# Layer 0's gated inner layer on one core: Silu on ScalarE and one VectorE product per tile, in place of Tanh and two products

**Profile.** How to read it: one execution, slowest core, us unless ns; L and a number is a source line. 1 busy time by engine, 2 the same in 40 slices (tenths; PEclk the granted TensorE clock), 3 DMA queues, 4 the chain that set the end, 5 groups by cost and what they waited for, 6 DMA issues and landing times. The chain is left out here.

```text
span 1790.6 us, 24103 instructions
## 1 busy us (share of the span) xinstructions
PE 1335.9 (75%) x9090; PEld 1049.7 (59%) x9090; DVE 1200.5 (67%) x1116; ACT 695.5 (39%) x1381; POOL 620.9 (35%) x471
## 2 busy tenths in 40 slices
PE   5526587686866768587788227789998989898886
PEld 1114476565755657476667215576767676777565
DVE  4549999898897989979983444454545555463532
ACT  2156254463634636454423121324242333333241
POOL 0015144544545455443632212142423232323112
PEclk8758688897978989788898567899999999999897
DMA  9331111012111201121000472616161616243310
GB/s 378 120 119 48 59 66 59 31 48 72 64 59 49 86 30 48 59 77 47 30 1 18 145 156 57 132 56 131 50 122 54 119 52 124 74 87 98 64 38 18
DMA packets 62026, 140.79 MB, mean 79 GB/s; under 512 B 14416, under 2 KB 32336, under 8 KB 53776
## 3 DMA queue, kind: packets, MB, share of 16 engines
q1 hardware_dynamic: 61968, 140.00, 27.5%
HBM read 113.76 MB, written 25.69 MB: 78 GB/s over the span
## 5 line engine op out<-in xcount | busy, mean ns | idle before, releaser
L759 PE MATMUL ys<-l_w,l_ident 128*128 128x256 f32 x1024 | 272.0, 426 | 94.1 <-DVE l_w L703 94.1
L759 PEld LDWEIGHTS ys<-l_w,l_ident 128*128 128x128 f32 x1024 | 221.7, 219 | 140.0 <-DVE l_w L703 100.8
L697 DVE TENSOR_TENSOR_SCAN l_w<-l_dA,l_w 128x2048 f32<-128x2048 f32 x64 | 286.3, 4473 | 1.7 <-ACT l_dA L552 0.9
L552 ACT ACTIVATE l_dA<-l_dt,l_A 128x255 f32<-128x255 f32 x512 | 210.9, 499 | 64.5 <-DVE l_dt L684 60.5
L776 PE MATMUL gu<-l_h2h,w 128*128 128x256 f32 (+1 forms) x704 | 196.0, 312 | 42.3 <-DVE l_hh L726 35.6
L504 POOL TENSOR_TENSOR l_hhl<-l_hh,l_hhh 128x256 fp32r<-128x256 f32 (+1 forms) x88 | 149.3, 1702 | 213.1 <-ACT l_hhh L567 213.0
L776 PE MATMUL gu<-l_h2l,w 128*128 128x256 f32 (+1 forms) x704 | 187.7, 300 | 0.0
L776 PEld LDWEIGHTS gu<-l_h2h,w 128*128 128x128 f32 (+1 forms) x704 | 144.2, 205 | 53.1 <-DVE l_hh L726 42.0
L670 DVE TENSOR_TENSOR l_w<-l_dtx,l_Bb 128x2048 f32<-128x2048 f32 x64 | 174.0, 2719 | 0.0
L1343 DVE TENSOR_REDUCE l_nm<-l_bank 128x6 f32<-128x768 f32 x128 | 118.0, 952 | 72.7 <-PE l_bank L1438 72.4
L703 DVE TENSOR_TENSOR l_w<-l_w,l_Cb 128x2048 f32<-128x2048 f32 x64 | 159.6, 2494 | 0.0
(11 more groups left out here) (194 smaller groups left out, 2972.3 us busy)
## 6 DMA issues: line engine op xcount, KB each, us to landing
l_Bb<-s_bc SPq DMA_DIRECT2D x16, 1024.0 KB, 4.8
l_Cb<-s_bc SPq DMA_DIRECT2D x16, 1024.0 KB, 6.9
wm<-in_wmod SPq DMA_DIRECT2D x6, 2048.0 KB, 13.5
l_Qs<-s_qk SPq DMA_DIRECT2D x96, 128.0 KB, 5.1
l_Ks<-s_qk SPq DMA_DIRECT2D x96, 128.0 KB, 7.2
raw<-in_w SPq DMA_DIRECT2D x8, 1024.0 KB, 13.0
s_qk<-l_rph SPq DMA_DIRECT2D x32, 256.0 KB, 2.2
s_qk<-l_rpl SPq DMA_DIRECT2D x32, 256.0 KB, 2.5
```

What stands on the lines that cost most here:

```text
L552: ins = act.activation(dA[:, s, n, 1:T], dt[:, k, 1:T], ACT.Exp, scale=A[:, k, h * NH + n:h * NH + n + 1])
L697: dve.tensor_tensor_scan(ws, dA[:, i % DR].rearrange("p n t -> p (n t)"), ws, 0.0, ALU.mult, ALU.add).then_inc(scanned.sem, 1)
L759: ins = pe.matmul(ys[:, k], ident[:], w[:, s, n], start=(h == 0 and k % 2 == 0 and n == 0), stop=(h == HALF - 1 and k % 2 == 1 and n == NH ...
```

**Timings so far.**

- median of three executions: 1790.38 us
- the profiled execution, its own time: 1792.41 us
- span in its trace: 1790.6 us
- mean granted TensorE clock: 0.858
- TensorE matmul busy: 1335.9 us (75%)
- VectorE busy: 1200.5 us (67%)
- ScalarE busy: 695.5 us (39%)
- GpSimd busy: 620.9 us (35%)
- layer 0, 220 to 310 us: VectorE / TensorE / ScalarE busy: 87.24 / 69.48 / 50.07 of 90 us
- layer 0, 400 to 490 us: VectorE / TensorE / ScalarE busy: 78.82 / 64.06 / 45.88 of 90 us
- from 900 us on (end of layer 0, layer 1): VectorE / TensorE / ScalarE busy: 431.03 / 725.02 / 274.54 of 890 us

**Task.**

```python
def _L0_ffn_ref(x, Wg, Wu, Wd, ag, au, ad):
    gate = jnp.einsum('bsh,ih->bsi', x, Wg) * ag
    up = jnp.einsum('bsh,ih->bsi', x, Wu) * au
    h = jax.nn.silu(gate) * up
    out = jnp.einsum('bsi,hi->bsh', h, Wd) * ad
    return out
...
    h = _layernorm(x, axis=-1) * (1 + cb) + sb
    x = x + gb * _L0_ffn_ref(h, ...)
```

**Modification.** ScalarE applies Silu instead of Tanh to the scaled gate, VectorE's first product of each tile and its signal go, and with them the two instructions that halved the scales. Exp and Tanh followed one another without a table load; a Silu between two groups of Exp brings a load of ScalarE's table each way. The tiles of a chunk are put together behind `after`: tiles 1, 3, 5, 7 and 8 move from before the decays and the C product of their chunk to behind them.

```diff
@@ -366,7 +366,6 @@
         gu_ps = S("gu_ps", MI, ahead=MI)
         sg_ready = S("sg_ready", MI)
-        q_ready = S("q_ready", MI)
         hh_ready = S("hh_ready", MI, ahead=GR)
@@ -379,7 +378,7 @@
         late = MI - 2
-        tiles_of = [([], []), ([], []), ([], [0]), ([1], [2]), ([3], [4]), ([5], [6]), ([7], []), ([8], [])]
+        tiles_of = [([], []), ([], []), ([], [0]), ([], [1, 2]), ([], [3, 4]), ([], [5, 6]), ([], [7]), ([], [8])]
@@ -627,7 +626,7 @@
                     wait(act, gu_ps, b, i + 1)
                     wait(act, hh_ready, b, max(i + 1 - GR, 0))
-                    act.activation(sg[0:r, s], gu[0:r, s, 0, :], ACT.Tanh, scale=ag(i, r)
+                    act.activation(sg[0:r, s], gu[0:r, s, 0, :], ACT.Silu, scale=ag(i, r)
                                    ).then_inc(sg_ready.sem, 1)
@@ -642,12 +641,6 @@
-
-            a0, a1 = vecs[:, 2 * KT:2 * KT + MI], vecs[:, 2 * KT + MI:2 * KT + 2 * MI]
-            dve.tensor_scalar(a0, a0, 0.5, None, ALU.mult).then_inc(set_up.sem, 1)
-            dve.wait_ge(set_up.sem, 5)
-            dve.tensor_tensor(a1, a1, a0, ALU.mult).then_inc(set_up.sem, 1)
-            dve.wait_ge(set_up.sem, 6)
@@ -719,9 +712,6 @@
                     wait(dve, sg_ready, b, i + 1)
-                    dve.scalar_tensor_tensor(sg[0:r, s], sg[0:r, s], 1.0, gu[0:r, s, 0, :],
-                                             ALU.add, ALU.mult).then_inc(q_ready.sem, 1)
-                    wait(dve, q_ready, b, i + 1)
                     wait(dve, down, b, max(i + 1 - HR, 0))
                     dve.scalar_tensor_tensor(hh[0:r, i % HR], gu[0:r, s, 1, :], au(i, r), sg[0:r, s],
                                              ALU.mult, ALU.mult).then_inc(hh_ready.sem, 1)
```

**Effect.** Slower: a run takes 2.1% more time than it did.

The changed kernel took 1829.78 us (median of four, 1827.14 to 1832.45) against 1792.49 us of before in the same comparison: a ratio of 1.0208, 95% interval 1.0186 to 1.023, about 37 us slower. I had forecast slower, but 1804 us.

A forecast was written before the change was run, and what follows sets the result against it. VectorE was taken to set the pace, with ScalarE's order, not its amount of work, as the limit. Net +2.6 us in each of seven bodies (+18 us) and -5 us in the last sample gave +13 us: 1804 us, range 1780 to 1826.

The forecast's parts named there:

- The step on chunk 3: Between hT's end and tile 1, two loads, the decays and Silu make the next scan 2.6 us later per sample.
- The step on chunks 4 and 5: ScalarE also has softplus and logarithm; four to five more loads make tiles 5 and 6 an estimated 2 us late.
- The small terms: Somewhat under 1 us lost at tiles waiting for second-norm features; some 1.8 us saved in tiles 7 to 10.
- The removed product: One VectorE product per tile, 0.42 us in 88 tiles, goes: at most 37 us saved.
- the forecast's case for a faster kernel: Loads hide behind VectorE except in chunk 3: 7 x 2.5 us and 5 us less, about 1768 us; faster 0.16.
- The number of loads: About 15 table loads added on ScalarE per sample, 1.28 us each, 19 us per sample, mostly fitting its idle time.
- The last sample: Each tile is a chain with no decays between; 0.44 us goes from each of eleven: -5 us.

**Why the prediction was right in its direction and wrong in its size.**

The forecast was 1804 us, slower; measured were 1829.8 us, a ratio of 1.0208, just above the range of 1780 to 1826 us. It expected the loss rightly as delays of the tiles for which VectorE waits, but costed them on ScalarE alone, put nothing down for the new order on TensorE, and came to a third of the loss. The direction holds with either cause alone: the new order alone took 1822.6 us, the loads alone in the old order with one product 1820.8 us, against 1794.7 us.

Layer 0 handles each sample in one body of eight chunks, 0 to 7, and each chunk has one scan on VectorE; the chunk's time below is from its scan's start to the next one's. The inner layer's tiles, 0 to 10, stand between these scans in seven bodies, and by themselves for the last sample. Times of a chunk are means of samples 3 to 6 where nothing else is said.

**The main cause.** There are two, the new order of the tiles and the added table loads, and together they outweigh what the removed product gives. Split up: the product left out, in the old order and with no loads, gave 17 us (ratio 0.9903). The new order on top of that cost 32 us (to 1.0084). The added loads on top of both cost 22 us (to 1.0208). The sum is 37 us, the measured loss. The new order alone, with Tanh and both products, took 1822.6 us against 1794.7 us. The parts don't simply add: with Silu in the old order the kernel took 1820.8 us, so the loads cost 39 us there, and the order only 15 us where the loads are. The intervals leave each of these parts uncertain by 6 to 11 us. In the traces layer 0's last output product starts at 986.1 us before, at 972.0 us with the product left out, at 1003.5 us with the new order on top and at 1020.1 us with the loads on top, so the parts are -14.0, +31.5 and +16.6 us there.

The order's loss lies in chunk 4, which went from 10.6 to 16.2 us in the changed kernel, by 33.7 us in all seven bodies; it took 15.9 us with no added loads. The loads' loss lies elsewhere: with the order new in both kernels they lengthened chunks 5, 2 and 1 by 13.8, 9.2 and 5.7 us over the seven bodies, chunk 4 by nothing (-0.5 us), and shortened chunk 3 by 12.1 us.

**The step on chunk 3: right in one body, wrong in sign in the sum.** The prediction took 2.6 us more per body there: hT's end (ScalarE's writing of the next sample's features), a load, the decays, a load, Silu. That sequence is just what the trace after shows (584.20 to 590.11 us). But chunk 3 went from 15.0 to 11.2 us, as the start of the sequence moved: counted from the scan of chunk 2, hT began after 27.3 us before (565.66 - 538.33, in one body) and after 22.1 us in the changed kernel (582.25 - 560.12), 5 us sooner. The prediction held this start fixed. The reason is GpSimd. Its two steps that hT waits for, before:

```profile
557.26 4.30 POOL L520 TENSOR_TENSOR l_gD<-l_vecs,l_colB 128x4 f32<-128x4 f32 x1 [8.57 <-DMA l_colB<-s_cols]
561.63 3.86 POOL L523 TENSOR_TENSOR l_yt<-l_hT,l_gD 128x1024 f32<-128x1024 f32 x1
```

and after:

```profile
579.90 0.20 POOL L519 TENSOR_TENSOR l_gD<-l_vecs,l_colB 128x4 f32<-128x4 f32 x1 [8.66 <-DMA l_colB<-s_cols]
580.19 1.90 POOL L522 TENSOR_TENSOR l_yt<-l_hT,l_gD 128x1024 f32<-128x1024 f32 x1
```

Before, VectorE's scan ran from 557.15 to 561.56, and the 4-element step took until exactly then. After, the load ahead of tile 0 held VectorE back until 580.65, GpSimd was first, and the scan took 5.71 us. Without the loads, in the new order, chunk 3 took 15.1 us: the 4 us come from the loads, by way of GpSimd. The Trainium skill (SBUF — State Buffer, "Who interferes with whom") states that the port pair that VectorE and GpSimd share is an exclusive lock, and that a VectorE instruction with two SBUF inputs contends with a GpSimd instruction that reads SBUF; the 4.30 us and the 5.71 us agree with it.

In sample 2 of the changed kernel GpSimd's first step began 0.81 us behind the scan (352.05 against 351.24) and took 3.61 us, again until the scan's end. There the forecast's sequence came out as written, and chunk 3 grew from 15.5 to 17.9 us, 2.4 us against the forecast 2.6. ScalarE's start of hT and VectorE's wait for tile 1 in that body:

```profile
359.76 1.93 ACT L579 ACTIVATE l_hT<-tp,l_colA 128x256 f32<-128x256 f32 x4 [9.04 <-POOL l_yt L522]
```

```profile
368.11 0.48 DVE L716 SCALAR_TENSOR_TENSOR l_hh<-gu,l_vecs,l_sg 128x256 f32<-128x256 f32 x1 [6.38 <-ACT l_sg L629]
```

In samples 3 to 6 of the changed kernel GpSimd was first each time, by 0.4 to 0.9 us; in samples 1 and 7 chunk 3 stayed as it was. Over the seven bodies it gave 12.9 us back, where the forecast added 2.6 us to each. So less than 1 us either way decided whether chunk 3 gained or lost.

**The step on chunks 4 and 5: the one that failed the forecast, right in sign, a third of the size.** It allowed 2 us per body for ScalarE's extra loads beside the softplus. Measured were +5.6 us in chunk 4 and +1.3 us in chunk 5, 40.8 us over the seven bodies. The miss is that ScalarE's list alone was costed, and that the order on TensorE was put at nothing. The same list also moved gate and up of tile 4 behind a chunk's state sums on TensorE, and tile 1 behind the decays and the C product, for which TensorE then idles. With TensorE alone put back into the old order chunk 4 fell from 15.9 to 12.5 us; with tile 1 alone put back, to 12.9 us. Chunk 5's part is the loads': 9.5 us without them in the new order, 11.8 us with them.

TensorE's clock adds a little to it. In the new order without loads TensorE idled 7.54 us ahead of tile 3's gate and up, the granted clock from 582 to 588 us was 0.50, the lower of its two levels, and gate and up with the down projection behind them took 5.4 us; in the old order without loads the idle time was 4.36 us, the granted clock from 564 to 575 us was 0.83, and the same work took 4.3 us. By these two bodies an estimated 1 us of chunk 4's 5.4 us goes by the clock; the clock was not varied by itself.

**The small terms.** For the load ahead of tile 0, where the next tiles wait for the features of the second norm, somewhat under 1 us per body was taken; chunk 2, where it stands, grew by 1.7 us, and by 8.1 us over the seven bodies. Against this 1.8 us per body were to be saved in tiles 7 to 10; their chunks 6, 7, 0 and 1 gave 0.9 us in samples 3 to 6, and over all seven bodies they lost 1.3 us, as chunk 1 grew in two of them.

**The removed product: roughly right.** At most 37 us of VectorE's work goes, and the forecast's case for a faster kernel took 22 us of it as gained; 17 us were measured with the product left out alone. VectorE's busy time fell only by 21.3 us, as the scans took 13.4 us more.

**The number of loads: rather high.** About 15 per sample were expected, 88 in all were added, 113 us of ScalarE. The Trainium skill (ScalarE: Activation LUTs, "What ACT_TABLE_LOAD costs") gives 1283 ns for a load, which the rows confirm, and a drain of 1380 ns with it. No such drain shows here: the activation before ended at 584.18, the load began at 584.20, and the next activation at 585.50. The measurement decides; a switch is 1.3 us.

**The last sample: wrong.** The prediction took 0.44 us off each of eleven tiles, 5 us. From the fourth tile on the spacing stayed 2.85 us in both kernels; 16 multiplications for gate and up and 4 for the down projection on TensorE, 16 x 0.12 + 4 x 0.23 us, are 2.8 us, so TensorE sets it. From the last scan's start to the last output product 63.9 us became 60.9 us, so 3 us were saved, ahead of these tiles and not in their spacing. With the 37.0 us that the last scan starts later (922.2 to 959.2 us; forecast 18 us) and 2.4 us more behind layer 0 this makes the 36.3 us of the two traces.

**What stays open.** In two of the seven bodies (the second and the last) chunk 1 grew by 3 us, from 9.8 to 12.7 and from 13.1 to 16.0 us, as the scan waited for decays that come behind two loads. It stayed at 9.8 and 13.1 us in the kernels without added loads, in either order, so it is the loads'; the wait itself was read from the trace. Of the order's 32 us, TensorE put back alone gave 14 us and tile 1 put back alone 8 us in the timed runs, though layer 0 ended 19.4 and 18.7 us sooner in their traces; behind layer 0 the traces differ by up to 16 us, which was not explained. Why the loads cost 39 us in the old order and 22 us in the new one was not tried; in the old order they lengthened chunk 5 by 26.5 us over the seven bodies, in the new one by 13.8 us.

**What to carry to other kernels.**

A cheaper instruction on the busiest engine pays only where nothing is put ahead of what that engine waits for: here 17 us were gained and 54 us spent. When one list orders the work on all engines, moving an item moves it on each of them, so the new order has to be walked through on every engine, TensorE's queue too, and not only on the one for which it was made. A function from another table set is to be costed at the place of each switch (1.3 us twice around every group), by what waits behind it there, and not by the engine's idle share: ScalarE was 39% busy and the loads still cost 22 to 39 us.

**What the runs showed of the hardware.**

A GpSimd operation on 128 x 4 elements took 0.20 us alone and 4.30 us when it was issued 0.11 us after a VectorE scan had begun; it ended with the scan. It did so in all five bodies of the kernel before in which it began during the scan of chunk 3, taking 2.22 to 4.30 us. The other way round, a scan that began while GpSimd worked on 128 x 1024 elements took 5.71 us instead of 4.41. That made chunk 3 shorter by 4 us in a kernel whose VectorE came later to it. In one body of the kernel before, GpSimd began 0.17 us ahead of the scan (665.69 against 665.86), its small step took 0.20 us, and chunk 3 took 13.3 us where the bodies beside it took 15.5 us.

A table load did not hide behind the wait for the tile's input. The wait is an instruction of its own here, and the load came behind it: in chunk 2 of the changed kernel ScalarE idled 6.08 us for TensorE's gate and up, and then loaded, so that the load lay on the path although ScalarE had been idle:

```profile
578.36 1.28 ACT L629 ACT_TABLE_LOAD   x1 [6.08 <-PE gu L766]
579.66 0.47 ACT L629 ACTIVATE l_sg<-gu,l_vecs 128x256 f32<-128x256 f32 x1
```
